# A four-layer convolution kernel: the centre tap of the 13x13 stage on ScalarE, the last layer's weights prepared on GpSimd earlier, another order of work in the last stage

**Trace summary.** One profiled execution on the slowest core, in us unless ns is written; L12 is line 12 of the kernel. 1 busy time (PEld: TensorE's weight loads), 2 busy tenths in 40 slices (PEclk: granted clock), 3 DMA queues, 4 the chain that ended last, 5 costly groups with the idle time before them and its releaser, 6 DMA issues.

```text
span 1788.8 us, 34315 instructions
## 1 busy us (share of the span) xinstructions
PE 1509.6 (84%) x9294; PEld 1104.1 (62%) x9294; DVE 1480.3 (83%) x3630; ACT 1156.0 (65%) x2387; POOL 538.0 (30%) x616
## 2 busy tenths in 40 slices
PE   0089799897778938999999999999999999999994
PEld 0033222224667826877787787887787787787773
DVE  7989878974998845788888888888888888888885
ACT  1099677865444416676777777777777776777762
POOL 3000566763243001223223223223223223223221
PEclk9999877867888968999999999999999999999997
DMA  6700456658354630112212212212212122122112
GB/s 191 242 1 0 122 171 177 193 162 289 83 148 109 159 68 24 48 39 45 59 35 47 59 35 47 58 35 47 48 46 47 39 55 47 35 59 47 35 36 36
DMA packets 105067, 144.14 MB, mean 81 GB/s; under 512 B 7713, under 2 KB 90145, under 8 KB 102706
## 3 DMA queue, kind: packets, MB, share of 16 engines
q1 hardware_dynamic: 79794, 118.32, 21.0%
q0 software_dynamic: 25216, 25.17, 10.0%
HBM read 76.36 MB, written 67.11 MB: 80 GB/s over the span
## 4 chain that ended last, share of the span: by engine, by line
PE 28%; DVE 27%; issue 16%; POOL 11%; ACT 3%; DMA 2%; DVEq 1%; POOLq 1%; SPq 0%; ACTq 0%
PE bank L1137 11%; DVE X L893 4%; POOL x L375 4%; PE bank L1203 3%; PE bank L1183 3%; POOL whi L964 3%; ACT X L1010 3%; DVE X L1275 3%; POOL ra L365 2%; DVE wlo L1316 2%; DVE X L1319 2%; DVE X L1331 2%; PE bank L1162 2%; PE bank L1166 2%; PE bank L1163 2%
## 5 line engine op out<-in xcount | busy, mean ns | idle before, releaser
L1137 PE MATMUL bank<-X 128*128 128x240 f16 (+1 forms) x5184 | 630.2, 274 | 52.7 <-DVE X L1255 39.1
L1137 PEld LDWEIGHTS bank<-X 128*128 128x128 f16 x5184 | 504.2, 99 | 141.5 <-issue 50.7
L463 PE MATMUL bank<-hbf,whi 128*128 128x480 bf16 (+2 forms) x640 | 188.4, 420 | 34.6 <-DVE hbf L671 10.4
L1010 ACT ACTIVATE X<-bank,X 128x256 f32<-128x256 f32 x256 | 117.7, 472 | 96.7 <-DVE X L1262 96.7
L893 DVE SCALAR_TENSOR_TENSOR X<-X 128x225 f32<-128x225 f32 (+1 forms) x320 | 150.4, 542 | 9.6 <-DVE X L893 8.6
L463 PEld LDWEIGHTS bank<-hbf,whi 128*128 128x128 bf16 x640 | 61.4, 110 | 131.2 <-issue 74.2
L975 POOL TENSOR_TENSOR X<-X 128x512 f16<-128x512 f32 x96 | 118.3, 1246 | 49.5 <-ACT X L1000 48.8
L1262 DVE TENSOR_REDUCE X<-bank 128x2 f32<-128x512 f32 x128 | 85.5, 687 | 51.5 <-PE bank L1183 51.3
L1203 PE MATMUL bank<-X 128*128 128x256 f32 x512 | 125.1, 388 | 1.0 <-ACT X L1026 1.0
L1018 ACT ACTIVATE X<-X 128x256 f32<-128x256 f32 x256 | 109.2, 505 | 19.7 <-DVE X L1269 19.7
L1183 PE MATMUL bank<-X 128*128 128x256 f32 x512 | 121.3, 380 | 0.3 <-DVE X L1225 0.3
(11 more groups left out here) (218 smaller groups left out, 3208.2 us busy)
## 6 DMA issues: line engine op xcount, KB each, us to landing
X<-in_x SPq DMA_DIRECT2D x32, 512.0 KB, 6.5
xin<-in_x SPq DMA_DIRECT2D x64, 256.0 KB, 2.7
x_scratch<-x SPq DMA_DIRECT2D x64, 256.0 KB, 2.1
xin<-x_scratch SPq DMA_DIRECT2D x32, 512.0 KB, 4.4
out<-x SPq DMA_DIRECT2D x32, 512.0 KB, 3.2
out<-wbuf POOLq DMA_DIRECT2D x32, 512.0 KB, 5.8
X<-in_band SPq DMA_DIRECT2D x8, 1536.0 KB, 9.7
xm_scratch<-xms SPq DMA_DIRECT2D x64, 128.0 KB, 2.4
```

The source lines that it names most:

```text
L463: ins = nc.tensor.matmul(o[:, :, yo, xo], w[:, n, tap, :], r[:, :, yi, xi], start=opens, stop=closes and tap == which[-1], skip_group_chec ...
L1010: nc.scalar.activation(ex[:, b, h, :], bank[:, (7, 4)[b], h * PIX:(h + 1) * PIX], ACT.Exp, bias=nmax[:, n:n + 1], accum_out=esum[:, n:n + ...
L1137: ins = nc.tensor.matmul(o[:, :, xo], w[:, 3 * g + tap, m, :], v[:, r, pair, :, e, xi], start=(part == 0 and tap == 1 and e == 0), stop=(p ...
```

**Timings so far.**

| | us |
|---|---|
| median of three executions | 1802.55 |
| profiled execution, its own time | 1790.4 |
| profiled execution, span of its trace | 1788.8 |

**Computes.**

```python
# layer 0: two 3x3 convolutions, activations and weights quantized to 4 bits, batch norm before each
# layer 1: on the first 64 channels
kern = jnp.pad(hid @ w2.T + b2, ...)                  # 3x3 taps of each image and channel
kern = kern + lk_spatial[None, :, 0]                  # 13x13, the same for all images
x1 = jnp.einsum('bchw,oc->bohw', x1, lk_channel)
y = conv(x1, kern)                                    # depthwise, 13x13
# layer 2: theta, phi, g are 1x1 convolutions; softmax(theta @ phi) @ g, 1x1 convolution, sigmoid(...) * x
# layer 3: three 3x3 convolutions of fv = v + 0.1 v**3 (v: x rounded to 8 bits) with g = g_pos - g_neg,
#          each rounded (adc), added with weights 1, 4, 2
```

**Patch.**

- 13x13 stage: ScalarE writes the centre tap (scaled copy) into the PSUM bank, and TensorE's band matmuls accumulate onto it; VectorE does five taps, TensorE still three. The images have a zero row above and below, so that VectorE's first tap covers the whole tile. The results go through four buffers instead of two.
- The last layer's weights: loaded at the end of the first stage, subtracted there, then scaled, transformed and split by GpSimd during the first convolution, stored to DRAM and loaded back in the 13x13 stage. Nothing of it is left on ScalarE; VectorE does the maximum in the first stage.
- Last stage: VectorE's `halves` and `ends` of the third group move from the start of the even step to the end of the odd one; the `gate` of the odd step moves into the even step behind the maxima, with the reciprocals between its parts; the last sum of layer 3, ScalarE's scaling of it and the accumulating store go one step later.

```diff
-DVE_TAPS = [4, 0, 2, 5, 6, 8]
-PE_TAPS = [1, 3, 7]
+SEED_TAP = 4
+DVE_TAPS = [1, 0, 2, 6, 8]
+PE_TAPS = [3, 5, 7]
+PROWS = HW + 2
+YR = 4
...
+        raw = xflat[:, NB * PIX - 2 * GW:NB * PIX]
...
+        uh = [whole(x1flat[:, n * GW // 3:(n + 1) * GW // 3]) for n in range(NG3)]
+        ul = whole(xinflat[:, 6 * P:6 * P + GW // 3])
...
+            sp.dma_start(raw[:, 0:GW], d["gpos"].rearrange("p a b -> p (a b)")).then_inc(s["s_gld"], 16)
+            sp.dma_start(raw[:, GW:2 * GW], d["gneg"]).then_inc(s["s_gld"], 16)
+
+            def load_x(i):
                 for k in range(XQ):
                     c = i * (XQ * XCH) + k * XCH
                     sp.wait_ge(s["s_xst"], c - (XQ - 1) * XCH)
                     sp.dma_start(X[:, bass.ds(c, XCH), :], x_cb[:, bass.ds(c, XCH), :]).then_inc(xld[k], 16)
+
+            with sp.Fori(1, NB // XCH // XQ - 1) as i:
+                load_x(i)
+            sp.wait_ge(s["s_gsub"], 1)
+            load_x(NB // XCH // XQ - 1)
...
+            for n in range(NG3):
+                sp.wait_ge(s["s_uh"], n + 1)
+                sp.dma_start(u_dram[0, :, n], uh[n].rearrange("p t m o -> p (t m o)")).then_inc(s["s_uhst"], 16)
+                sp.wait_ge(s["s_ul"], n + 1)
+                sp.dma_start(u_dram[1, :, n], ul.rearrange("p t m o -> p (t m o)")).then_inc(s["s_ust"], 16)
+            sp.wait_ge(s["s_uhst"], NG3 * 16)
+            sp.wait_ge(s["s_ust"], NG3 * 16)
...
+            count = [0]
+
+            def link(ins):
+
+                count[0] += 1
+                ins.then_inc(s["s_gsub"], 1)
+                pool.wait_ge(s["s_gsub"], count[0])
+
+            pool.wait_ge(s["s_wlo"], 2)
+            pool.wait_ge(s["s_wmax"], 10)
+            pool.wait_ge(s["s_gld"], 2 * 16)
+            link(pool.tensor_tensor(gdif, raw[:, 0:GW], raw[:, GW:2 * GW], ALU.subtract))
+            pool.wait_ge(s["s_gmax"], 1)
+            pool.partition_all_reduce(wred[:, 11:12], wred[:, 10:11], P, RMAX).then_inc(s["s_gmaxall"], 1)
             pool.wait_ge(s["s_bn1v"], 1)
             pool.tensor_tensor(col[:, 2:3], col[:, 1:2], neghalf[:, 0:1], ALU.pow).then_inc(s["s_bn1r"], 1)
+            pool.wait_ge(s["s_gscale"], 1)
+            link(pool.tensor_scalar(gdif, gdif, wred[:, 13:14], None, ALU.mult))
+            for n in range(NG3):
+                g0, g1_, g2_ = (gdif[:, n * GW // 3:(n + 1) * GW // 3].rearrange("p (t x o) -> p t x o", x=3, o=P)[:, :, x, :]
+                                for x in range(3))
+                link(pool.tensor_scalar(uw[:, :, 4, :], g0, 0.25, None, ALU.mult))
+                link(pool.tensor_scalar(uw[:, :, 1, :], g1_, 0.5, None, ALU.mult))
+                link(pool.tensor_copy(uw[:, :, 5, :], g2_))
+                link(pool.tensor_tensor(gsum, g0, g2_, ALU.add))
+                link(pool.tensor_tensor(gmid, uw[:, :, 4, :], g2_, ALU.add))
+                link(pool.tensor_tensor(uw[:, :, 2, :], gsum, g1_, ALU.add))
+                link(pool.tensor_tensor(uw[:, :, 0, :], gsum, g1_, ALU.subtract))
+                link(pool.tensor_tensor(uw[:, :, 3, :], gmid, uw[:, :, 1, :], ALU.add))
+                link(pool.tensor_tensor(uw[:, :, 1, :], gmid, uw[:, :, 1, :], ALU.subtract))
+                link(pool.tensor_scalar(uw[:, :, 0:3:2, :], uw[:, :, 0:3:2, :], -1.0 / 6.0, None, ALU.mult))
+                link(pool.tensor_scalar(uw[:, :, 1:4:2, :], uw[:, :, 1:4:2, :], 1.0 / 6.0, None, ALU.mult))
+                pool.tensor_copy(uh[n], uw).then_inc(s["s_uh"], 1)
+                pool.wait_ge(s["s_uh"], n + 1)
+                wait(pool, s["s_ust"], 16 * n)
+                pool.tensor_tensor(ul, uw, uh[n], ALU.subtract).then_inc(s["s_ul"], 1)
+                pool.wait_ge(s["s_ul"], n + 1)
...
+            dve.wait_ge(s["s_gsub"], 1)
+            V.tensor_reduce(wred[:, 10:11], gdif, AX_X, ALU.max, apply_absolute_value=True).then_inc(s["s_gmax"], 1)
...
+            dve.wait_ge(s["s_gmaxall"], 1)
+            link(V.tensor_scalar(wred[:, 11:12], wred[:, 11:12], 1e-30, 1e30, ALU.max, ALU.min))
+            link(V.tensor_scalar(wred[:, 12:13].bitcast(I32), wred[:, 11:12].bitcast(I32), 0x7F800000, None, ALU.bitwise_and))
...
-                    wait(pe, s["s_ybank"], q - 3)
+                    pe.wait_ge(s["s_seed"], q + 1)
                     for h in range(2):
                         nc.tensor.matmul(bank[:, jq % 4, 0:PIX], xt[:, jq % 2, h, :],
-                                         band[:, k, c, (1 - h) * P:(1 - h) * P + PIX], start=(h == 0), stop=False,
+                                         band[:, k, c, (1 - h) * P:(1 - h) * P + PIX], start=False, stop=False,
                                          skip_group_check=True)
...
-            def weights(t):
-
-                if t == 16:
-                    act.wait_ge(s["s_gscale"], 1)
-                    nc.scalar.activation(gpos, gpos, ACT.Copy, scale=wred[:, 13:14]).then_inc(s["s_gact"], 1)
...
-                if t in (30, 32, 34):
-                    n = (t - 30) // 2
-                    act.wait_ge(s["s_gact"], 6)
-                    nc.scalar.activation(uhi[:, 3 * n:3 * n + 3], u6[:, 3 * n:3 * n + 3], ACT.Copy).then_inc(s["s_gact"], 1)
...
+                    k, c = j // CCH, j % CCH
+                    first = (i * (2 * CCH) + j - 4) // 2 if isinstance(i, int) else i * CCH + (j - 4) // 2
+                    if live(first, PD // 2):
+                        act.wait_ge(s["s_y"], first * (2 * DTAPS) + j % 2 + 1)
+                    nc.scalar.activation(bank[:, j % 4, 0:PIX], xmt[:, k, c, HW:HW + PIX], ACT.Copy,
+                                         scale=kern[:, bass.ds(t * TAPS + SEED_TAP, 1)]).then_inc(s["s_seed"], 1)
...
-            def add_to_x1(q):
-
-                pool.wait_ge(s["s_y"], YSTEPS * (q + 1))
-                pool.dma_start(x1_bc[:, q * CCH:(q + 1) * CCH, :], yt[:, q % 2], accum_op=ALU.add).then_inc(y_st[q % 2], 16)
-
-            pool.wait_ge(s["s_gld"], 2 * 16)
+            pool.wait_ge(s["s_u2"], band_free)
             pool.wait_ge(s["s_xp"], TS_ * NT)
-            pool.tensor_tensor(gpos, gpos, gneg, ALU.subtract).then_inc(s["s_gsub"], 1)
+            pool.memset(xmt.rearrange("p r c (y x) -> p (r c) y x", x=HW)[:, :, 0:PROWS:PROWS - 1, :], 0.0).then_inc(s["s_pad"], 1)
             for k in range(8):
                 pool.wait_ge(x1_st[k], 16 * NT // 8)
-            add_to_x1(0)
-            pool.wait_ge(s["s_gmax"], 1)
-            pool.partition_all_reduce(wred[:, 11:12], wred[:, 10:11], P, RMAX).then_inc(s["s_gmaxall"], 1)
...
-            for n in range(NG3):
-                if n == 1:
-                    add_to_x1(3)
-                pool.wait_ge(s["s_gact"], 7 + n)
-                pool.tensor_tensor(ulo[:, 3 * n:3 * n + 3], u6[:, 3 * n:3 * n + 3], uhi[:, 3 * n:3 * n + 3], ALU.subtract) \
-                    .then_inc(s["s_gready"], 1)
-            for q in range(4, NCH):
-                add_to_x1(q)
+            for q in range(NCH):
+                pool.wait_ge(s["s_y"], YSTEPS * (q + 1))
+                pool.dma_start(x1_bc[:, q * CCH:(q + 1) * CCH, :], yt[:, q % YR], accum_op=ALU.add).then_inc(y_st[q % YR], 16)
 
         @block.vector
         def _(dve):
             V = nc.vector
 
-            def step(t, j, i):
-
-                if live(t, PD // 2):
-                    if isinstance(t, int) and t == 5:
-                        dve.wait_ge(s["s_gsub"], 1)
-                        V.tensor_reduce(wred[:, 10:11], gpos, AX_X, ALU.max, apply_absolute_value=True).then_inc(s["s_gmax"], 1)
...
-                        V.reciprocal(wred[:, 13:14], wred[:, 15:16]).then_inc(s["s_gscale"], 1)
-                    k, c = j * 2 // CCH, j * 2 % CCH
...
-                    for n, tap in enumerate(DVE_TAPS):
-                        (yo, yi), (xo, xi) = shifted(tap // 3 - 1), shifted(tap % 3 - 1)
-                        for e in range(2):
-                            src = xmt[:, k, c + e, :].rearrange("p (y x) -> p y x", y=HW)[:, yi, xi]
...
-                            if n == 0:
-                                dve.wait_ge(s["s_toe"], 2 * t + e + 1)
-                                add = bank[:, (2 * j + e) % 4, 0:PIX].rearrange("p (y x) -> p y x", y=HW)
-                            else:
-                                dve.wait_ge(s["s_y"], 2 * DTAPS * t + 2 * n + e - 1)
-                                add = dst
-                            ins = V.scalar_tensor_tensor(dst, src, kern[:, bass.ds(t * (2 * TAPS) + e * TAPS + tap, 1)], add,
-                                                         ALU.mult, ALU.add)
-                            ins.then_inc(s["s_y"], 1)
...
+            for t in range(PD // 2):
+                chunk, c = t * 2 // CCH, t * 2 % CCH
+                k, r = chunk % 2, chunk % YR
+                if c == 0:
+                    dve.wait_ge(xmt_ld[k], 16 * (chunk // 2) + 16)
+                    wait(dve, y_st[r], 16 * (chunk // YR))
+                for n, tap in enumerate(DVE_TAPS):
```

(122 more changed lines are left out.)

88 lines of the change are left out of this document (21 added, 67 removed).

**Predicted.** VectorE was taken to limit the 13x13 stage before, TensorE's 147 us after; the terms -48 + 5 + 18 - 30 + 3 = -52 us gave 1750 us, with a range of 1705 to 1790 us.

**Effect.** The kernel now needs 3.5% less time.

| | before | after |
|---|---|---|
| median of four executions each, us | 1803.79 | 1738.86 |
| lowest to highest, us | 1801.29 to 1807.84 | 1734.12 to 1749.81 |
| profiled execution, its own time, us | 1790.4 | 1740.59 |
| span of its trace, us | 1788.8 | 1738.9 |

The ratio is 0.9647, with a 95% interval of 0.9597 to 0.9696: 64.9 us less by the medians, 49.9 us less between the two traces. Medians in this document are of all executions, ratios of the fast ones alone (those within 1.5% of their kernel's fastest), so the two need not divide into each other.

What follows compares the result with a forecast made beforehand.

Steps and rivals of the forecast that it cites:

- forecast -48 us: 13x13 stage: would fall from 203 us to 155 us, with ramps and some waits for loads and seeds included.
- The reading: 13x13 stage: GpSimd's 7.64 us subtraction stretches VectorE's ten taps from 3.76 to 11.01 us; TensorE's 147 us limits afterwards.
- the sixth tap's leaving VectorE: 13x13 stage: VectorE left with about 64 x 5 x 0.38 = 122 us of taps, below TensorE's 147 us.
- forecast +18 us: First convolution: GpSimd's weight work delays VectorE's nearly saturated rounding by about 18 us.
- The sum: First convolution: three splits of 5.3 us and the additions, roughly 30 us of GpSimd work, give about 18 us of delay.
- forecast +5 us: First stage: the maximum and its small operations lengthen it by an estimated 5 us.
- forecast -27 us: Last stage: 30 us won from TensorE's 43 us wait for VectorE's `ends`, 3 us lost on the longer drain.
- longer drain: Last stage: the longer drain at its end costs 3 us.
- statistics and maxima take back part: Last stage: later statistics and maxima take some of the 43 us wait back, leaving 30 us won.
- `ends` standing ahead of the maxima: Last stage: moving `ends` ahead of the step's maxima removes most of TensorE's wait, 43 us over 32 batches.
- The case for slower: First convolution blocked almost throughout (+50 us), last stage waiting for maxima (+40 us): 1850 us; chance of slower 0.05.

**Why the prediction was right in its total, and where its steps missed.**

The forecast was 1750 us with a range of 1705 to 1790 us; the kernel took 1738.86 us, 64.9 us less than before. The measured outcome has three causes. VectorE is no longer held up in the 13x13 stage, most of all by GpSimd's weight arithmetic, which left it, and the stage fell from 210.6 to 159.1 us. VectorE's new order of work in the last stage, above all what was moved with the odd step's gate, took TensorE's waits out of it, and the stage fell from 1146.7 to 1099.1 us. And the same GpSimd arithmetic cost 28.2 us in the first convolution, where it went.

**The 13x13 stage, forecast -48 us, measured -51.5 us.** The reading was that GpSimd's two-input operations keep VectorE's taps from running, and that TensorE's 2.30 us a channel would limit the stage afterwards. That held: TensorE is busy 151.41 of 160 us. Read from the old trace, GpSimd's ten long operations (40 us of them) stretched VectorE's groups of ten taps, 3.76 us alone, by 30 us in all; the waits for its own result cost VectorE 8.6 us, the maximum over the weights with what hung on it 6.6 us, and three pauses in its loop, which the prediction did not name, 6.8 us. That is 52 us. No run put GpSimd's arithmetic alone back into the stage, so these shares are a reading of the trace. The step that failed is the one that counted the sixth tap's leaving VectorE (five taps, 122 us) as needed for it. With the centre tap back on VectorE the stage took 157.7 us and the kernel 1734.0 us, since six taps take VectorE 4.60 us a pair, exactly TensorE's 4.60 us. The part of the change that its title names first, the centre tap on ScalarE, brings nothing that can be measured once the others are there. Whether it would have brought something with GpSimd's work still in the stage was not tried.

**The first convolution, forecast +18 us, measured +28.2 us.** The mechanism was right, as the kernel without GpSimd's weight work shows: the stage took 95.4 us again, and the whole 1702.32 us. VectorE's rounding to bfloat16 went from 417 to 707 ns, 64 times 0.29 = 18.6 us. The sum counted only the splits and the additions, and these cost 15.2 us; three casts from float32 to float16, with one input, cost another 3.1 us. The term that the sum left out, and the step that failed, is the single scaling of all weights, 9.04 us long and with one tensor as its input. It starts 0.23 us ahead of VectorE's scaling `a`, which then takes 8.89 us instead of 0.29, and the whole convolution starts 8.6 us later; the two together make 27.2 of the 28.2 us. The Trainium skill, "SBUF — State Buffer", section "Who interferes with whom", says that VectorE and GpSimd arbitrate for a shared pair of ports, that a VectorE instruction in a 2-port perf mode or with two SBUF inputs needs it, and that whoever issues first has it for the whole instruction. The trace agrees for the long scaling (8.89 us beside 9.04), for the subtractions (4.16 us beside 4.60) and for the casts (2.07 us beside 2.10). It does not agree for GpSimd's scalings by a constant: six roundings that began well inside one of 2.2 to 2.6 us took 0.40 to 0.43 us, and a 128x128 scaling of VectorE 0.28 us inside one of 1.26 us. The long scaling differs from these by its factor, which it reads per partition, and by its contiguous rows; which of the two counts was not tried. The Trainium skill says in the same section that an instruction with one SBUF input outside those modes does not contend, and the batch norm statistics at their usual 0.68 us beside a 4.60 us subtraction agree.

**The first stage, forecast +5 us, measured +3.6 us.** The maximum over 3456 columns is 3.73 us of it; over all six traces of changed kernels the stage is 3.6 to 6.6 us longer than before.

**The last stage, forecast -27 us (-30 and +3 for a longer drain), measured -47.6 us.** (`halves` and `ends` are VectorE's additions on layer 3's products; `ends` reads the PSUM bank that TensorE needs next. `gate` applies the attention's result to the images.) Two things missed. The size: the forecast let statistics and maxima take back part of TensorE's 24.8 us of waiting in 500 us, and nothing was taken back: its idle time went to 3.4 us in 500, 1.5 us a batch or 47 us over 32. That is the whole of the 47.6 us, so the 3 us for a longer drain do not show either. The cause: the forecast put the gain down to `ends` standing ahead of the maxima. With only that moved the stage took 1125.4 us, less than half the gain, because the wait came back in part behind the maxima (9.9 us in 500 for ScalarE's weights). With halves and ends where they had been, `ends` behind the maxima again, and all the rest of the new order it took 1085.2 us, and TensorE was busy for all of 500 us. The step that failed is thus the path: it is not the maxima that made `ends` late, but the work ahead of both. As the orders read, the old odd step ended with the gate, 3.1 us of VectorE (1.65, 0.69 and 0.75, the first beside a GpSimd subtraction), whose results TensorE does not need at once, and halves, maxima and ends all stood behind it. That it is the gate, and not the statistics, now ahead of the maxima, or the last sum, a step later, is argued and not shown: they were moved together. The move of halves and ends does not add to this but takes 14 us back. The traces suggest how: halves and ends now stand ahead of the even step's maxima, the last sum, which stands ahead of them too, comes beside a GpSimd subtraction and takes 2.04 instead of 1.21 us, and ScalarE waits 46.0 us in 500 for the maxima, against 22.7 us without the move. No run tests it.

**The second convolution, forecast nothing, 17.4 us longer in the trace.** Its program is untouched, TensorE's matmuls there took 239.79 us at a granted clock of 0.67 instead of 217.40 us at 0.77, and VectorE's work was the same (197.85 and 198.05 us). The kernel before took 236.4 us there in another execution, at a clock of 0.85. So the stage moves by more than ten microseconds with the clock, and by the estimate from the untraced executions about 2 us of the 17.4 belong to the medians (264 and 262 us). This is also why the medians differ by 64.9 us and the traces by 49.9: the other four stages differ by 67.3 us. That all six traces of changed kernels have 261 to 269 us there, and the two of the kernel before 248.6 and 236.4, stays unexplained; a slow first convolution is not the reason, for with the first convolution short again the stage took 266.9 us in its trace as well, and 255 us by the estimate at its median, beside 254 us for the kernel before on the same chip.

**The case for slower**, 50 us of blocking in the first convolution and a new wait for the maxima of 40 us, did not come: GpSimd is at work there for 71 us, but VectorE is held up for less than half of that (27 us in its rounding and its scaling), since its statistics and its copies out of PSUM keep their 0.68 us beside all of GpSimd's operations, and its rounding is not held by scalings by a constant. Of a new wait behind the maxima TensorE shows 3.4 us in 500, by estimate 7 us over the whole stage.

**What to carry to other kernels.**

Before work is given to an idle GpSimd, see what VectorE runs at that time: here GpSimd's additions, subtractions and casts held VectorE's two-input taps or its rounding until they ended, and one scaling of 9 us that started just ahead of a 0.3 us operation on the critical path cost 8.6 us, while GpSimd's scalings by a constant held nothing up, and VectorE's statistics were not held by anything. So price each GpSimd operation by the row of a like one, and not all by one rule. When an engine is relieved of an operation, compare the periods of the two engines per unit of work first; if they are already level after the rest of the change (here 4.60 and 4.60 us), the move brings nothing. In a software pipeline on fixed orders, look for the operations of the late engine that nobody waits for in this step and move those behind the ones that feed the bottleneck; then try each move alone, as two moves can take from each other (here 62 us for one, 48 us for both).

**What the runs showed of the hardware.**

One-input operations of GpSimd can hold VectorE as two-input ones do: a 9.04 us scaling with a factor per partition held a 0.29 us scaling for 8.89 us, a 2.10 us cast a 0.42 us rounding for 2.07 us, and a 4.60 us subtraction another for 4.16 us. Others do not: inside scalings by a constant of 2.2 to 2.6 us the same rounding took 0.40 to 0.43 us. The same TensorE work of the second convolution took 200.02, 217.40 and 239.79 us in three executions, two of them of the same kernel, at granted clocks of 0.85, 0.77 and 0.67: between the levels of 1.2 and 2.4 GHz (0.5 and 1.0), so part of the stage ran at each: in the kernel after the clock was 1.00 from 250 to 265 us and 0.50 from 320 to 330 us. Between 1000 and 1500 us, in the last stage, the granted clock was 1.00 before and after. Executions of the kernel before ran from 1785.35 us at a mean clock of 0.941 to 1808.95 us at 0.923, so traces have to be compared stage by stage before a difference of 1% is put down to a change.
